# A twelve-stage perceiver: context rows fetched one phase earlier, waits for stores moved, scores placed ahead of the turn in one attention

## The chip, the core and the metric

The kernel runs as one program on one core of a Trainium2 chip. The metric is device time in microseconds, from launch to end, as the median of several runs. Engines are named as the profile names them: PE (matrix products; PEld is its weight load), DVE (vector), ACT (scalar), POOL, and SP, the queue that issues all DMAs of this kernel.

## What is computed

The state `x` has 64 batches of 32 tokens with 256 features; the context `ctx` has 64 batches of 257 rows. Four layers each add a cross attention, a self attention and a feed-forward block. The parts that the change touches:

```python
x = x + _L0_xattn_ref(_layernorm(x), ctx_1024, mask, ...)  # masked; inside it layer norms and an MLP
x = x + _L0_ffn_ref(_layernorm(x), ...)                    # 8 experts, 2 picked per token
x = x + _L1_xattn_ref(_layernorm(x), ctx_1024, ...)        # 16 heads, bias by relative position
x = x + _L1_ffn_ref(_layernorm(x), ...)                    # ends with 8 experts
x = x + _L2_xattn_ref(_layernorm(x), ctx_1024, ...)        # one head, 4 D features into W_qv
x = x + _L3_xattn_ref(_layernorm(x), ctx_1024, ctx_1024, fside, ...)  # one head, phi added
x = x + _L3_ffn_ref(_layernorm(x), ...)                    # 16 experts and 2 shared

# the heart of _L1_xattn_ref
logits = jnp.einsum('bhqd,bhkd->bhqk', q, k) * SCALE + bias
attn = jax.nn.softmax(logits, axis=-1)
out = jnp.einsum('bhqk,bhkd->bhqd', attn, v)
```

## The kernel before

**Phases.** The state stays on the chip as `x_T`, features on partitions. The program is a chain of some fifty phases (`phase`, line 71). Each is a block in which every engine runs its own written list of instructions; semaphores order them, and a phase ends only when all five engines have come to its end. So an SP that waits at the end of a phase holds back the first PE instruction of the next. Weights of a stage are put on a list, `core.pending`; the next `layer_norm` or `linears` issues them from SP and waits for all of them at its end (`load_pending`, line 414, one semaphore `loaded`). Where a `layer_norm` also projects (`jobs`), PE waits for the whole list before its first projection (line 170).

**Cross attention with 16 heads** (`cross_attention`, line 1062) runs twice: masked in layer 0, with a bias by position ("unmasked") in layer 1. It goes through the 64 batches, two in one pass of a hardware loop. In one step of batch b, PE turns p of b (`turn`, line 1250: eight 128x128 transposes into banks 4 and 5), makes the scores of b+1 (`scores`, into banks 0 to 3), the keys of b+2 (`keys`, into banks 4 and 5 again), the values of b+2 (`values`, bank 6), and the result of b (`results`, bank 7). DVE copies half of the turned p (`pt`, line 1404; ACT the other half), adds the bias to the scores and takes the maxima (`tops`, line 1367, in two halves of two lines each: sum L1377, maximum L1381), copies the keys of b+2 to `k_t` (line 1365) and closes b (`own`, four short instructions from L1387 on). ACT makes the exponentials from `neg`, the maxima. Two waits matter below:

```python
pe.wait_ge(k_ready, START + b + 1)                   # scores(b): the copied keys of b
pe.wait_ge(pt_dve, START + b - 1 ...)                # keys(b): banks 4 and 5 read out by the pt copies
```

**Single attention** (`cross_single`, line 1424) runs in layers 2 and 3. It takes four batches at a time, 16 groups, four buffers deep: SP fetches 1 MB of context rows and 4 KB of last rows for a group (lines 1468, 1470), PE transposes them (`item`, line 1479), and before its first transposes of a group it waits for them. The phases ahead of it are a `layer_norm` and, without any DMA, an elementwise step (in layer 3 a `linear` too).

**Experts.** `gates` (line 1689) makes the gate table, stores it to HBM from `gate_t`, and SP waits for the store at the end of the phase. The next phase, `experts_sum` (line 1813) or `experts_glu` (line 2040), fetches rows of it, broadcast to all partitions, as the first thing that SP does. `gates` itself has loaded the first expert's weights.

**Butterflies** (line 2776) work beside the MLP of layer 0 and store two folded weight matrices for layer 2; SP waits for both stores (`keep`, line 2911) at the end of that phase. The next phase is a `layer_norm`.

## Time and profile before

| | |
|---|---|
| median of 3 runs | 3485.16 us (3482.83 to 3487.09) |
| the profiled execution | 3492.1 us, span 3490.3 us |
| mean granted clock of PE | 0.915 of full |
| busy, share of the span | PE 86%, PEld 61%, DVE 57%, ACT 37%, POOL 13% |
| loop of the unmasked attention | about 1400 to 1780 us of the span |
| single attention, layers 2 and 3 | from 2257 and from 2704 us |
| starts of the expert stages | 990, 2106 and 3186 us |

All rows below come from the profiled execution. Times are microseconds from its start. The granted clock is the share of PE's full clock that the chip allows in a stretch; its two levels are 2.4 GHz (1.00) and 1.2 GHz (0.50). A timeline row gives, in square brackets, how long the engine stood idle before the instruction and what ended that.

### The profile page before, as it was taken

Reading aid. Unit: us, or ns where it says so; the run is one execution under the profiler, and the core shown is the slowest. Engines: PE = TensorE matmul, PEld = TensorE weight load, DVE = VectorE, ACT = ScalarE, POOL = GpSimd, SP = SyncE. Lnnn points to the kernel's source line nnn. Section 1 sums busy time; section 2 is a strip of 40 time slices with the busy share of each in tenths; the row PEclk is TensorE's granted clock in tenths of the full one; section 3 lists DMA queues with packets and bytes.
Section 4 is the critical chain, followed back from the end, with each engine's and each line's share of the span. In section 5 each row is a group of like instructions: output and inputs, shape, how many; then the busy total and the mean of one; then the engine's idle time right before and its main releaser. Section 6 shows DMA issues by size and latency. Waiting matters only on the chain. (4 is left out here: it accounts for less than half of the span.)

```text
span 3490.3 us, 95237 instructions
## 1 busy us (share of the span) xinstructions
PE 2994.0 (86%) x38563; PEld 2120.9 (61%) x38563; DVE 1995.8 (57%) x3663; ACT 1304.5 (37%) x2453; POOL 464.7 (13%) x736
## 2 busy tenths in 40 slices
PE   6779998986679998899986858798988989987999
PEld 3357774434467785777755436463565547775887
DVE  3556665845455554788855568653343455545665
ACT  2446663121144452555534330140252334423333
POOL 2223330010000000333313330000000000000000
PEclk8889999986789999999997979898999889998999
DMA  2021112300111110211100003240000520002342
GB/s 73 2 69 52 52 52 98 109 29 10 21 65 46 48 36 24 65 45 45 45 16 3 14 5 106 70 150 0 10 25 10 184 90 1 2 1 67 115 128 96
DMA packets 125855, 181.42 MB, mean 52 GB/s; under 512 B 19666, under 2 KB 94738, under 8 KB 121490
## 3 DMA queue, kind: packets, MB, share of 16 engines
q1 hardware_dynamic: 125620, 178.02, 16.7%
q8 instruction: 180, 2.95, 0.4%
q14 instruction: 55, 0.45, 0.0%
HBM read 171.21 MB, written 4.68 MB: 50 GB/s over the span
## 5 line engine op out<-in xcount | busy, mean ns | idle before, releaser
L117 PE MATMUL banks<-x_high,w_high 128*128 128x512 f32 x800 | 320.5, 401 | 39.0 <-DVEq L2032 12.9
L272 POOL TENSOR_TENSOR diag<-sb_ident,rstd 128x512 f32<-128x512 f32 x68 | 70.8, 1041 | 1930.7 <-DVE rstd L309 1930.7
L117 PE MATMUL banks<-x_low,w_high 128*128 128x512 f32 x800 | 316.2, 395 | 0.0
L117 PE MATMUL banks<-x_high,w_low 128*128 128x512 f32 x800 | 315.9, 395 | 0.0
L108 DVE TENSOR_TENSOR h_low<-h,h_high 128x512 fp32r<-128x512 f32 x232 | 159.7, 692 | 187.4 <-ACT h L1958 109.4
L232 ACT ACTIVATE sq<-cen 128x1024 f32<-128x1024 f32 x68 | 71.9, 1057 | 429.4 <-DVE cen L279 429.4
L117 PEld LDWEIGHTS banks<-x_high,w_high 128*128 128x128 f32 x800 | 152.8, 191 | 89.7 <-issue 18.2
L117 PE MATMUL banks<-ctx_high,w_high 128*128 128x258 f32 x512 | 159.0, 311 | 36.3 <-DVE pt L1404 18.2
L117 PEld LDWEIGHTS banks<-x_high,w_low 128*128 128x128 f32 x800 | 152.7, 191 | 33.3
L117 PEld LDWEIGHTS banks<-x_low,w_high 128*128 128x128 f32 x800 | 153.1, 191 | 29.1
L1256 PE MATMUL banks<-sb_ident,p 128*128 128x128 f32 x1024 | 140.4, 281 | 32.8 <-DVE k_t L1365 17.5
L1314 ACT ACTIVATE p<-p,neg 128x257 f32<-128x257 f32 x256 | 116.6, 503 | 120.9 <-DVE neg L1381 120.9
L1954 ACT ACTIVATE h_high<-banks,b 128x512 fp32r<-128x512 f32 x128 | 89.0, 695 | 186.2 <-PE banks L117 162.4
L1164 POOL TENSOR_TENSOR ctx_low<-ctx,ctx_high 128x514 fp32r<-128x514 f32 x128 | 153.8, 1202 | 30.4 <-ACT ctx_high L1331 26.7
L117 PE MATMUL banks<-ctx_low,w_high 128*128 128x258 f32 x512 | 147.2, 287 | 0.0
L117 PE MATMUL banks<-ctx_high,w_low 128*128 128x258 f32 x512 | 147.0, 287 | 0.0
L117 PEld LDWEIGHTS banks<-ctx_high,w_high 128*128 128x128 f32 x512 | 98.7, 193 | 67.9 <-issue 52.1
L1256 PEld LDWEIGHTS banks<-sb_ident,p 128*128 128x128 f32 x1024 | 111.0, 142 | 42.2 <-issue 22.1
L2009 DVE SCALAR_TENSOR_TENSOR y<-banks,b,gate 128x512 f32<-128x512 f32 x128 | 95.7, 747 | 66.9 <-PE banks L117 58.2
L1314 ACT ACTIVATE p<-banks,neg 128x257 f32<-128x257 f32 x256 | 100.8, 478 | 79.4 <-DVE neg L1381 79.4
L187 PE MATMUL banks<-sb_x_T,sb_mean_w 128*128 128x512 f32 x192 | 102.0, 668 | 29.8 <-PEq L78 29.8
L1365 DVE COPY k_t<-banks 128x514 f32<-128x514 f32 x128 | 88.2, 689 | 64.7 <-PE banks L117 64.7
(448 smaller groups left out, 7164.1 us busy)
## 6 DMA issues: line engine op xcount, KB each, us to landing
ctx<-in_ctx_t SPq DMA_DIRECT2D x128, 257.0 KB, 2.7
rows<-in_ctx SPq DMA_DIRECT2D x32, 1024.0 KB
gate<-scratch_gates SPq DMA_DIRECT2D x36, 512.0 KB, 4.0
gate<-scratch_gates SPq DMA_DIRECT2D x16, 1024.0 KB
w<-in_L_ffn_Wgu SPq DMA_DIRECT2D x36, 256.0 KB, 2.7
w<-in_L_ffn_w SPq DMA_DIRECT2D x16, 512.0 KB, 5.1
q<-in_L_ffn_up_weights SPq DMA_DIRECT2D x7, 1024.0 KB, 4.7
q<-in_L_ffn_down_weights SPq DMA_DIRECT2D x7, 1024.0 KB, 4.8
```

The source lines that it names most:

```text
L108: return nc.vector.tensor_tensor(low, x, high.bitcast(F32), ALU.subtract)
L117: ins = pe.matmul(to, w, x, start=(n == 0), stop=(n == last))
L187: ins = pe.matmul(core.psum[t % 2], core.mean_w[:, :], src[:, k, blk(t)], start=(k == 0), stop=(k == KC - 1))
L232: nc.scalar.activation(sq[:, t % 2, :, :], cen[:, :, blk(t)], ACT.Square).then_inc(squared, 1)
L272: nc.gpsimd.tensor_tensor(diag[:, t % 2, :, :], bcast(core.ident[:, :], 4), bcast(rstd[:, 4 * t:4 * t + 4], P, 2), ALU.mult).then_inc(diag ...
L1164: nc.gpsimd.tensor_tensor(ctx_low[j][:, :, 0:M], ctx_sb[j][:, :, :], ctx_high[j][:, :, 0:M].bitcast(F32), ALU.subtract).then_inc(lows, 1)
L1256: ins = pe.transpose(banks[:, 4 + u, r * P:(r + 1) * P], p[j][:, r, u * P:(u + 1) * P], core.ident[:, :])
L1314: ins = nc.scalar.activation(p[j][:, r, :], banks[:, r, 0:M] if masked else p[j][:, r, :], ACT.Exp, bias=neg[j][:, r:r + 1])
L1365: nc.vector.tensor_copy(k_t[j][:, :, :], banks[:, 4:6, 0:M]).then_inc(k_ready, 1)
L1954: nc.scalar.activation(h_high[:, t % 2, m, :], banks[:, m, :], ACT.Relu, bias=b1_sb[j][:, m:m + 1]).then_inc(h_highs, 1)
L2009: nc.vector.scalar_tensor_tensor(out=y[:, t % 2, m, :], in0=banks[:, y_at + 2 * (t % 2) + m, :], scalar=b2_sb[j][:, m:m + 1] if b2 is not ...
```

## The change

Four edits, with no arithmetic changed.

1. **Unmasked attention.** PE makes the scores of b+1 ahead of the turn of b, and the values of b+2 ahead of the keys of b+2. DVE does the first half of `tops(b + 1)` ahead of the `pt` copy of b, the second half after it. The masked attention keeps its order.
2. **Early rows.** `begin_rows` puts the rows of the first two groups on the pending list of the stage's `layer_norm`, into tiles that then serve as two of the four buffers; `cross_single` neither issues them nor waits for them.
3. **Gates.** SP no longer waits for the stored gate table in `gates`; it waits for it as its first step in `experts_sum` and `experts_glu`, on a semaphore `gates_kept` that is never cleared. `gate_t` moves to memory that outlives the phase.
4. **Butterflies.** The wait for the two stores moves from the end of the MLP's phase to SP's list in the `layer_norm` behind it.

```diff
@@ layer_norm
         load_pending(core, block, loaded)
+        if stores is not None:
+            @block.sync
+            def _(sp):
+                sp.wait_ge(*stores)
@@ cross_attention, PE
             def batch(b, j, ahead):
+                if not masked and ahead >= 1:
+                    scores(b + 1, 1 - j)
                 turn(b, j, ahead)
-                if ahead >= 1:
+                if masked and ahead >= 1:
                     scores(b + 1, 1 - j)
-                if masked and ahead >= 1:
                     values(b + 1, 1 - j)
+                elif ahead == 2:
+                    values(b + 2, j)
                 if ahead == 2:
                     keys(b + 2, j)
-                    if not masked:
-                        values(b + 2, j)
                 results(b, j)
@@ cross_attention, DVE (tops now does one half h)
             def batch(b, j, ahead):
+                if not masked and ahead >= 1:
+                    tops(b + 1, 1 - j, 0)
                 dve.wait_ge(p_turned, START + b + 1)
...
                 if ahead >= 1:
-                    tops(b + 1, 1 - j)
+                    if masked:
+                        tops(b + 1, 1 - j, 0)
+                    tops(b + 1, 1 - j, 1)
@@ new
+def begin_rows(core, sb, ctx_rows, groups):
+    begun = [(sb(f"rows_early{g}", P, 4, 2, D), sb(f"last_early{g}", 4, D)) for g in range(groups)]
+    for g, (rows, last) in enumerate(begun):
+        core.pending += [(rows[:, :, :, :], ctx_rows[4 * g:4 * g + 4, 0:2 * P, :].rearrange("b (p c) f -> p b c f", c=2)),
+                         (last[:, :], ctx_rows[4 * g:4 * g + 4, 2 * P, :])]
+    return begun
@@ cross_single
-        rows_sb, last_sb = sb("rows", P, 4, 2, D, n=DEEP), sb("last", 4, D, n=DEEP)
+        rows_sb = [r for r, _ in begun] + sb("rows", P, 4, 2, D, n=DEEP - len(begun))
+        last_sb = [r for _, r in begun] + sb("last", 4, D, n=DEEP - len(begun))
...
-                if n == 0:
-                    pe.wait_ge(rows_in[g % DEEP], START + 32 * (g // DEEP + 1))
+                if n == 0 and g >= len(begun):
+                    pe.wait_ge(rows_in[g % DEEP], START + 32 * (g // DEEP + (g % DEEP >= len(begun))))
@@ gates
-            sp.dma_start(gate_rows[0:E, :], gate_t[:, :]).then_inc(kept, 16)
-            sp.wait_ge(kept, START + 16 * (1 + shared))
+            sp.dma_start(gate_rows[0:E, :], gate_t[:, :]).then_inc(core.gates_kept, 16)
+            if shared:
+                sp.wait_ge(kept, START + 16 * shared)
@@ experts_sum; experts_glu likewise, ahead of its first fetch_gate
+            sp.wait_ge(core.gates_kept, 16 * core.gate_stores)
             for j in range(2):
                 fetch_rest(j, j)
@@ Butterflies.keep
-        queue.wait_ge(self.kept, 32)
@@ l0_xattn
-        mlp(core, xn, f1, fb1, f2, fb2, xn, aside=Butterflies(core, core.dram, scratch, q, o, mem))
-    layer_norm(core, xn, core.x, (g3, b3), add=core.x)
+        aside = Butterflies(core, core.dram, scratch, q, o, mem)
+        mlp(core, xn, f1, fb1, f2, fb2, xn, aside=aside)
+        layer_norm(core, xn, core.x, (g3, b3), add=core.x, stores=(aside.kept, 32))
@@ l2_xattn and l3_xattn
+    begun = begin_rows(core, sb, d["ctx"], 2)
     layer_norm(core, core.x, xn)
```

On PE in the unmasked loop, before: `v_tok,pt` is the result (L1269), `sb_ident,p` the turn (L1256), `k_t,q_pad` the scores (L1239), `ctx_high,w_high` a product of the keys, `w_high,ctx_low` one of the values.

```order
L117 MATMUL banks<-w_high_20,ctx_low_20 128x256
L1269 MATMUL banks<-v_tok_20,pt 32x17 x32
L1256 MATMUL banks<-sb_ident,p_20 128x128 x8
L1235 ISA
L1239 MATMUL banks<-k_t_20,q_pad_20 64x257 x8
L1201 REGISTER_ALU
L117 MATMUL banks<-ctx_high_20,w_high_20 128x258
```

The same place in the changed program (its line numbers are a few higher, 1274, 1261 and 1244 for the three):

```order
L118 MATMUL banks<-ctx_high_20,w_low_20 128x258
L1274 MATMUL banks<-v_tok_20,pt 32x17 x32
L1240 ISA
L1244 MATMUL banks<-k_t_20,q_pad_20 64x257 x8
L1261 MATMUL banks<-sb_ident,p_20 128x128 x8
L1226 REGISTER_ALU
L118 MATMUL banks<-w_high_20,ctx_high_20 128x256
```

Behind the result of one batch the scores now stand first, then the turn, then the values; the keys come last ahead of the next result.

On DVE in the same loop, before: `pt` is the copy of the turned p, `p_20` the sum of scores and bias, `neg_20` the negated maximum, `k_t_20` the copied keys, `whole_20` the first of the four closing steps.

```order
L1404 COPY pt<-banks 128x512
L1369 REGISTER_ALU
L1377 TENSOR_TENSOR p_20<-banks,bias 128x514
L1379 ISA
L1381 TENSOR_REDUCE neg_20<-p_20 128x2
L1377 TENSOR_TENSOR p_20<-banks,bias 128x514
L1379 REGISTER_ALU
L1381 TENSOR_REDUCE neg_20<-p_20 128x2
L1364 REGISTER_ALU
L1365 COPY k_t_20<-banks 128x514
L1387 TENSOR_TENSOR whole_20<-banks,tail_part_20 128x68
```

The changed program there:

```order
L1382 TENSOR_TENSOR p_20<-banks,bias 128x514
L1383 ISA
L1385 TENSOR_REDUCE neg_20<-p_20 128x2
L1408 REGISTER_ALU
L1410 COPY pt<-banks 128x512
L1382 TENSOR_TENSOR p_20<-banks,bias 128x514
L1383 REGISTER_ALU
L1385 TENSOR_REDUCE neg_20<-p_20 128x2
L1370 REGISTER_ALU
L1371 COPY k_t_20<-banks 128x514
L1391 TENSOR_TENSOR whole_20<-banks,tail_part_20 128x68
```

One sum and one maximum now stand ahead of the `pt` copy; the copied keys and the closing steps keep their places.

On SP, the expert stage of layer 0, before (`gate_t` is the table in SBUF, `bank1_6` the store's semaphore, `b_0_16` a bias of an expert):

```order
L1753 DMA scratch_gates<-gate_t 8x2048 [waits bank1_5,bank1_7]
L78 UNCONDITIONAL_BRANCH [waits bank1_6]
L1867 UNCONDITIONAL_BRANCH [waits barrier_Pool_Activation_PE_DVE_SP_release]
L1875 DMA b_0_16<-in_L_ffn_b 128x4
L1877 DMA b_0_16<-in_L_ffn_b 128x2
L1878 DMA gate_16<-scratch_gates 128x2048
```

And in the changed program:

```order
L1775 DMA scratch_gates<-gate_t 8x2048 [waits bank1_5,bank1_7]
L79 UNCONDITIONAL_BRANCH
L1890 UNCONDITIONAL_BRANCH [waits barrier_Pool_Activation_PE_DVE_SP_release]
L1898 DMA b_0_16<-in_L_ffn_b 128x4 [waits gates_kept]
L1900 DMA b_0_16<-in_L_ffn_b 128x2
L1901 DMA gate_16<-scratch_gates 128x2048
```

The wait on the store moved past the end of the phase and the barrier, onto the first fetch of the next phase.

## Rows read from the trace of the kernel before

**Rows 1.** Windows, unmasked loop: us, busy (x) per engine, PEclk, DMA share, GB/s.

```profile
1410.00:1770.00 360.00, 331.26 (x6830) 283.12 (x6829) 290.27 (x606) 211.31 (x427) 126.82 (x244) 1.00 0.17 44
```

**Rows 2.** Timeline, PE, there: start, us, line, operation [idle before <-releaser].

```profile
1599.05 1.09 PE L1256 MATMUL banks<-sb_ident,p 128*128 128x128 f32 x8 [0.32 <-issue]
1600.07 0.69 PE L1239 MATMUL banks<-k_t,q_pad 32*64 32x257 f32 x16
1601.10 0.36 PE L117 MATMUL banks<-ctx_high,w_high 128*128 128x258 f32 x1 [0.34 <-DVE pt L1404]
...
1604.13 0.74 PE L1269 MATMUL banks<-v_tok,pt 128*32 128x17 f32 x64
1604.80 1.09 PE L1256 MATMUL banks<-sb_ident,p 128*128 128x128 f32 x8
...
1610.83 1.09 PE L1256 MATMUL banks<-sb_ident,p 128*128 128x128 f32 x8 [0.32 <-issue]
```

**Rows 3.** Timeline of DVE in the first of these batches.

```profile
1600.26 0.69 DVE L1404 COPY pt<-banks 128x512 f32<-128x512 f32 x1 [0.43 <-PE banks L1256]
1600.87 0.69 DVE L1377 TENSOR_TENSOR p<-banks,bias 128x514 f32<-128x514 f32 x1
...
1602.20 0.68 DVE L1377 TENSOR_TENSOR p<-banks,bias 128x514 f32<-128x514 f32 x1
```

**Rows 4.** Timeline of PE in the masked attention's loop.

```profile
340.68 0.69 PE L1239 MATMUL banks<-k_t,q_pad 32*64 32x257 f32 x16
341.16 0.64 PE L1246 MATMUL banks<-hid,sb_ones 1*64 1x257 f32 x16
...
343.83 0.74 PE L1269 MATMUL banks<-v_tok,pt 128*32 128x17 f32 x64
344.89 1.09 PE L1256 MATMUL banks<-sb_ident,p 128*128 128x128 f32 x8 [0.32 <-DVE k_t L1365]
...
349.08 0.74 PE L1269 MATMUL banks<-v_tok,pt 128*32 128x17 f32 x64
350.03 1.06 PE L1256 MATMUL banks<-sb_ident,p 128*128 128x128 f32 x8 [0.21 <-DVE k_t L1365]
```

**Rows 5.** Waits of SP: line <- releaser: us, times, longest.

```profile
SPq L78 <- DMA scratch_w_down<-fly_down: 4.0, 1, 4.0
```

**Rows 6.** Windows, from the butterflies to the next layer norm.

```profile
702.00:704.00 2.00, 0.93 (x1) 0.50 (x2) 0.00 (x0) 0.00 (x0) 0.00 (x0) 0.56 0.04 13
```

**Rows 7.** Timeline of PE, the first products of two layer norms.

```profile
703.07 6.64 PE L187 MATMUL banks<-xn,sb_mean_w 128*128 128x512 f32 x8 [5.38 <-PEq L78]
...
2651.13 3.67 PE L187 MATMUL banks<-sb_x_T,sb_mean_w 128*128 128x512 f32 x8 [1.18 <-PEq L78]
```

**Rows 8.** Timeline, SP and PE, start of layer 2's single attention.

```profile
2256.63 0.38 SPq L1468 DMA_DIRECT2D rows<-in_ctx  x1
...
2261.86 3.76 PE L1492 MATMUL banks<-sb_ident,rows 128*128 128x128 f32 x16 [10.23 <-DMA last<-in_ctx]
```

**Rows 9.** Timeline, SP and PE, start of layer 3's single attention.

```profile
2704.45 0.38 SPq L1468 DMA_DIRECT2D rows<-in_ctx  x1
...
2710.79 3.76 PE L1492 MATMUL banks<-sb_ident,rows 128*128 128x128 f32 x16 [7.56 <-DMA last<-in_ctx]
```

**Rows 10.** Windows of that start; timeline, PE, first projection of its layer norm.

```profile
2710.00:2715.00 5.00, 4.06 (x18) 3.29 (x18) 0.41 (x1) 2.42 (x4) 0.00 (x0) 0.50 1.00 375
...
2664.95 3.60 PE L177 MATMUL banks<-xn,Wq 128*128 128x512 f32 x8
```

**Rows 11.** Waits of SP's queue for the stored gates.

```profile
SPq L78 <- DMA scratch_gates<-gate_t: 6.4, 3, 2.2
```

**Rows 12.** Timeline, the three expert stages: first reader of the gates.

```profile
995.90 0.69 ACT L1954 ACTIVATE h_high<-banks,b 128x512 fp32r<-128x512 f32 x1 [18.19 <-DMA gate<-scratch_gates]
...
2111.20 0.75 DVE L2009 SCALAR_TENSOR_TENSOR y<-banks,b,gate 128x512 f32<-128x512 f32 x1 [8.67 <-DMA gate<-scratch_gates]
...
3191.25 0.69 DVE L2230 TENSOR_TENSOR unit<-act_g,banks 128x512 f32<-128x512 f32 x1 [8.34 <-PE banks L117]
```

More of the change, by code:

```diff
@@ L1365, in keys, with tops @@
                 nc.vector.tensor_copy(k_t[j][:, :, :], banks[:, 4:6, 0:M]).then_inc(k_ready, 1)
[L1367 removed]
+            def tops(b, j, h):
                 dve.wait_ge(scores_ready, START + b + 1)
@@ L1372, in tops @@
                     dve.wait_ge(p_turned, START + b - 1)
[L1373 to L1381 removed]
+                two_rows = slice(2 * h, 2 * h + 2)
+                s = banks[:, two_rows, 0:M]
+                if not masked:
+                    nc.vector.tensor_tensor(p[j][:, two_rows, :], s, bias[:, two_rows, :], ALU.add).then_inc(summed, 1)
+                    dve.wait_ge(summed, START + 2 * b + h + 1)
+                    s = p[j][:, two_rows, :]
+                nc.vector.tensor_reduce(neg[j][:, two_rows], s, AX, ALU.max, negate=True).then_inc(topped, 1)
             def own(b, j):
@@ L1418, in _, with cross_single @@
             keys(0, 0)
-            tops(0, 0)
+            tops(0, 0, 0)
+            tops(0, 0, 1)
             keys(1, 1)
             loop(dve, batch)
-def cross_single(core, q, out, ctx_rows, row_w, row_src, row_bias, phi=None, phi_w=None, tops=None, product=None):
+def begin_rows(core, sb, ctx_rows, groups):
[4 more added lines that the diff above has]
+    return begun
+def cross_single(core, q, out, ctx_rows, row_w, row_src, row_bias, phi=None, phi_w=None, tops=None, product=None,
+                 begun=()):
     nc = core.nc
@@ L1686, in _, with gates @@
                 take(g)
-def gates(core, x, parts, w, bias, gate_rows, experts, first, shared=0, aside=(), split=True):
+def gates(core, x, parts, w, bias, gate_rows, gate_t, experts, first, shared=0, aside=(), split=True):
     nc = core.nc
@@ L3360, in l2_xattn @@
                         for k in range(KC)])
-    cross_single(core, q, hat, d["ctx"], w_sim, xn, b_sim[:, 0:1], tops=tops, product=xn)
+    cross_single(core, q, hat, d["ctx"], w_sim, xn, b_sim[:, 0:1], tops=tops, product=xn, begun=begun)
     context_mean(core, xn, tops, mixed)
```

37 lines of the change are left out of this document (17 added, 20 removed).

## Prediction

> **What bounds the kernel now.** I read the page first: PE is busy 86% of the span, so work that is taken off another engine counts only where PE waits for it. Then the waits, for the places where PE stands still, and then timelines of just the places that the diff touches. The reader is to see two kinds of place.
>
> The first is the loop of the unmasked attention, where PE is busy 331.26 of 360 us at full clock [rows 1]. Its timeline [rows 2] shows the steps of a batch end to end: turn to scores 1.02 us (1599.05 to 1600.07), scores to first key product 1.03 (1600.07 to 1601.10, of which 0.34 is a wait for DVE's `pt` copy), keys and values 3.03 (1601.10 to 1604.13), result to the next turn 0.67 (1604.13 to 1604.80). That is 5.75 us a batch. The second batch of a pass takes 6.03 (1604.80 to 1610.83), because the hardware loop goes round behind it. A mean batch takes 5.89 us. So PE loses about 0.34 + 0.28/2 us a batch, 62 times.
>
> The second kind are starts of phases, where one DMA holds everybody. PE idles until context rows have landed at the start of both single attentions [rows 8, 9]; SP holds the end of a phase for 4.0 us at the butterflies [rows 5] and for 6.4 us in three goes at the gates [rows 11].
>
> **The change, part by part.**
>
> *The unmasked loop.* No instruction is added or removed; four move. On PE the new order is scores(b+1), turn(b), values(b+2), keys(b+2), result(b). The 0.34 us wait should go: between the turn and the keys now stand the values, 1.5 us of products that need neither `pt` copy. What is late next is the copy of the keys. Scores(b+2) now come straight behind the result and need `k_t` of b+2, whose keys ended just before that result; before, values stood in between. The masked loop has this very dependence already, since its turn waits for the same copy, and shows the price: result to next turn takes 0.95 us (349.08 to 350.03), and 1.06 where the loop goes round (343.83 to 344.89), both ended by `k_t` [rows 4]. So going round costs 0.11 there and not 0.28, since the wait covers it.
>
> The new batch is then: scores to turn, 0.53, taken from the 0.48 us that scores need before the next product follows when nothing waits (340.68 to 341.16 [rows 4]) plus 0.05 for the change of tile shape; turn 1.02; values and keys 3.03; result to scores 0.95. That is 5.53 us, and 5.64 where the loop goes round.
>
> DVE has a chain of its own of nearly the same length. Half of `tops` takes 1.33 us (1600.87 to 1602.20) and the `pt` copy 0.69 [rows 3]. Counted from the start of the scores: 0.69 for them and 0.12 to reach DVE (the turn ended at 1600.14, the copy began at 1600.26), then 1.33, then 0.69, then 0.15 back to PE (the copy ended at 1600.95, the keys began at 1601.10). The keys may begin at 2.98. PE comes to them at 0.53 + 1.02 + 1.5 = 3.05. With 0.07 us between the two chains, some batches will lose a little to the other one, so I take 5.65 as the mean. The gain is 62 x (5.89 - 5.65) = 15 us. The bounds: nothing, if the key copy's wait eats all, and 24 us at 5.50.
>
> *Butterflies.* SP's last work in that phase is the issue of the second store; then it waits 4.0 us, alone. That wait moves to a `layer_norm` in which SP has nothing else to do and which lasts far longer (another one's first projection came 13.8 us behind its first product [rows 7, 10]), so it is hidden: -4.0 us. If that cover were gone it would cost the same 4.0 again. Behind it the clock counts. Before, PE stood idle for 5.38 us and the granted clock fell in that gap, to a mean of 0.56 between 702 and 704 [rows 6]; its first eight products took 6.64 us against 3.67 at full clock in another layer norm after a gap of 1.18 us [rows 7]. With the wait gone the gap is about 1.4 us, and I take the full difference: -3.0. Together -7.0, between -4 and -7.
>
> The Trainium skill, "TensorE: Matmul & The Clock Gate", section "What's actually happening", says that the watch over PE's activity runs freely and does not restart with the program, so that the moment of a change of level differs from run to run. By it the 3.0 us could stay lost although the gap is short, and this term would be 4.0; the rows of the two layer norms stand for the shorter gap at full clock, and I go by them.
>
> *Early rows, layer 2.* SP issued the first rows at 2256.63 and PE's first transposes began at 2261.86 [rows 8]. With the rows there, PE can begin about 0.2 us behind SP's first step: -5.0. The 2 MB now load beside the `layer_norm`, which does not project and waits for them only at its end. Below, 3: if PE's half-clock stretch after the gap shifts against the work; above, 8.
>
> *Early rows, layer 3.* The same start lasts from 2704.45 to 2710.79 [rows 9], so -6.1. PE's gap shrinks with it from 7.56 to about 1.5 us, so I expect the level to hold as in [rows 7]. Before, the stretch behind the gap ran at 0.50, with PE busy 4.06 of 5 us [rows 10]; at full clock up to half of the 4.06 comes back: -2.0. Together -8.1, between -5 and -12. The price to look for: this `layer_norm` projects, and its first projection waits for the whole pending list, now with the rows in it. Seven loads go out first. The first 1 MB landed 5.2 us behind its issue in layer 2 [rows 8], the second cannot take longer than as much again, and the projection began 13.8 us behind the first product of the phase [rows 7, 10]. With some 4.7 us for the seven issues (estimate, from 0.38 us an issue [rows 8] and one stall) the rows are there 7 to 15 us behind the start: most likely no cost, at worst 1.5 us.
>
> *Gates.* Each of the three waits ended its phase 2.1 to 2.2 us late [rows 11]. But the first fetch of the next phase still follows the store, so only a stage whose first wait is not for the gates gains all of it [rows 12]. In layer 3 the first reader waits for PE: -2.1. In layer 1 it waits for the gates, whose fetch only loses the barrier ahead of it, about an issue's length of 0.38 us [rows 8]: -0.4. In layer 0 ACT waits for the gates, but PE fills its four banks 2.1 us sooner meanwhile: between -0.4 and -2.1, I take -1.3. Together -3.8, between 0 and -6.4.
>
> *The sum.* 15 + 7.0 + 5.0 + 8.1 + 3.8 = 38.9 us. The profiled execution took 3492.1 us, of which its span is 3490.3; from it the changed kernel would take 3453.2. The median of the runs lies 6.9 us lower, at 3485.16, and I predict for that: 3446.3.
>
> **Rivals.**
>
> *The loop gains nothing.* The wait for `k_t` takes the whole place of the wait for `pt`, plus the loop's turn-round. For it: both chains above end within 0.07 us of each other, and any extra hand-over of 0.24 us eats the gain. Against it: the masked loop, with two more groups of instructions on PE, runs 5.14 us a batch (344.89 to 350.03). The rest stays: 3485.2 - 23.9 = 3461.3.
>
> *The clock gives nothing back.* The level falls at the butterflies and in layer 3 although the gaps are shorter. The 3.0 and the 2.0 us go: 3485.2 - 33.9 = 3451.3. Against it: the other layer norm of [rows 7], at full clock behind a gap of 1.18 us. The section of the Trainium skill named above would allow this case.
>
> *The clock gives more.* If the start in layer 2, where 16 transposes took the same 3.76 us as in layer 3 [rows 8, 9], runs at full clock too, half of that comes back, 1.9 us, and the loop at 5.55 us a batch gives 6 more: 3438.
>
> *Slower.* DVE becomes the bound of the loop. In its list the `pt` copy now stands behind half of `tops`, and the keys stand behind the copy. If that half, 1.33 us, came fully onto the path in each batch, because DVE is still closing the batch before when the scores are ready, the loop would take 62 x 1.33 = 82 us more, less the 23.9 of the rest: 3544. It decides from 23.9/62 = 0.39 us a batch above today's 5.89. Against it: on today's numbers DVE is only 0.07 us from the path on the good side.
>
> *It does not do what it says.* Layer 3's projection waits for the early rows longer than the start gains, above 6 us. The bound above is 1.5; even so the sum would stand at 33.
>
> **How the numbers follow.** The sum as forecast, with its inner bounds: 0.60. The loop gains nothing: 0.20. Clock gives nothing: 0.06. Clock and loop give more: 0.10. Slower: 0.04. The predicted time is the forecast's, 3446. Its inner bounds (loop 9 to 20, butterflies 4 to 7, rows 10 to 16, gates 2 to 5) give 3438 to 3456; the range takes in the loop's rival at 3461 and part of the upper one: 3434 to 3463. A measurement of this kernel can tell about 0.2%, 7 us, from no change. All cases but one are faster by more: 0.95; the slower rival splits into same 0.02 and slower 0.03.
>
> **What would show it.** In the loop: keys begin without a wait for `pt`, scores wait for `k_t`, and turns follow each other at 5.65 us on average; at 5.89 the first rival holds. If DVE's copied keys end ahead of the result but the keys wait for `pt`, DVE is the bound. At the layer norm behind the butterflies, eight products in 3.7 us. In both single attentions, no idle time that a DMA of rows ended. In layer 3's layer norm, no wait of the first projection for a DMA. In the expert stages, PE's first product 2 us closer to the store. I am wrong if stages that the diff does not touch move by more than a few us, or if the loop's batch lies outside 5.5 to 5.9.

## Result and profile after

The changed kernel took 3454.84 us (median of four runs, 3452.81 to 3458.90) beside 3483.99 us of the kernel before on the same chip (3476.39 to 3487.09): a ratio of 0.9918, 95% interval 0.9905 to 0.9932. A second comparison gave 3457.21 beside 3489.92 us, 0.9908 (0.9891 to 0.9924). So the gain is 29 to 33 us, where 38.9 was forecast; 3446 had been predicted, and 3434 to 3463 holds the result. The profiled execution of the changed kernel took 3456.12 us, its span 3454.3 (before: 3492.1 and 3490.3).

The total can't say which term was off, but SP's queue can: each stage begins with a load of its own. The time from one such load to the next is the stage, and the kernels of the experiments give each stage several times, with its part of the change and without. The stage behind the butterflies, for instance, runs from the second store to the next layer's first load, 25.38 us (timeline of SP, changed kernel):

```profile
700.93 0.37 SPq L2942 DMA_DIRECT2D scratch_w_down<-fly_down  x1
...
726.31 0.37 SPq L426 DMA_DIRECT2D W_qv<-in_L_attn_W_qv  x1
```

| stage, us | without its part (kernels) | with it (kernels) | mean difference | forecast |
|---|---|---|---|---|
| unmasked attention, from its first tail load | 410.48 to 411.28 (3) | 404.53 to 406.48 (4) | -5.8 | -15 |
| second store to next load | 32.41, 32.50 (2) | 25.38 to 25.39 (11) | -7.1 | -7.0 |
| layer 2's single attention | 218.34 to 220.11 (3) | 209.22 to 216.20 (10) | -5.2 | -5.0 |
| layer 3's single attention | 192.56 to 193.39 (3) | 181.94 to 188.75 (11) | -8.2 | -8.1 |
| gates, layer 0, store to next stage | 363.78 to 364.65 (3) | 363.00 to 365.36 (11) | -0.6 | -1.3 |
| gates, layer 1, store to next stage | 128.37 to 130.63 (3) | 127.23 to 130.08 (11) | -1.4 | -0.4 |
| gates, layer 3, store to end | 305.68 to 307.37 (3) | 304.84 to 306.76 (11) | -1.5 | -2.1 |

A kernel whose own experiment alters a stage is left out of that stage's row. The differences add up to 29.8 us, which agrees with the 29 and 33 of the two comparisons. The butterflies, both single attentions and the gates together are within 0.4 us of the forecast, and the loop is not. Only the first two rows are that sharp: the two attentions spread over 7 us between kernels, and the gates' ranges without and with the change overlap, so a closeness of 0.4 us is in part luck there. A stage that the diff doesn't touch, layer 0's self attention, ran 216.02, 216.21 and 220.18 us in the three kernels without the moved store wait and 212.99 to 218.07 in the eleven with it, 3.2 less in the mean, which belongs to none of the terms; PE's granted clock there has a mean of 0.60 from 840 to 940 us, before and after. So two single profiles (36.0 us between the spans here) say less than the table.

**The loop after.** Windows of the unmasked loop (columns as in [rows 1]), at full clock as before:

```profile
1402.00:1762.00 360.00, 332.70 (x6866) 289.23 (x6869) 297.62 (x614) 213.36 (x432) 127.83 (x247) 1.00 0.16 44
```

Timeline of PE over two batches, one pass of the hardware loop; it answers to [rows 2]:

```profile
1588.16 0.69 PE L1244 MATMUL banks<-k_t,q_pad 32*64 32x257 f32 x16 [0.43 <-DVE k_t L1371]
...
1591.02 0.28 PE L118 MATMUL banks<-w_high,ctx_low 128*128 128x256 f32 x1
1591.40 0.36 PE L118 MATMUL banks<-ctx_high,w_high 128*128 128x258 f32 x1
...
1593.02 0.74 PE L1274 MATMUL banks<-v_tok,pt 128*32 128x17 f32 x64
1594.12 0.69 PE L1244 MATMUL banks<-k_t,q_pad 32*64 32x257 f32 x16 [0.36 <-DVE k_t L1371]
1594.74 1.09 PE L1261 MATMUL banks<-sb_ident,p 128*128 128x128 f32 x8
1595.59 0.37 PE L118 MATMUL banks<-w_high,ctx_high 128*128 128x256 f32 x1
...
1596.97 0.28 PE L118 MATMUL banks<-w_high,ctx_low 128*128 128x256 f32 x1
1597.09 0.34 PE L118 MATMUL banks<-ctx_high,w_high 128*128 128x258 f32 x1
...
1598.69 0.74 PE L1274 MATMUL banks<-v_tok,pt 128*32 128x17 f32 x64
1599.86 0.69 PE L1244 MATMUL banks<-k_t,q_pad 32*64 32x257 f32 x16 [0.43 <-DVE k_t L1371]
```

And DVE there (answering to [rows 3]):

```profile
1589.24 0.69 DVE L1382 TENSOR_TENSOR p<-banks,bias 128x514 f32<-128x514 f32 x1 [0.41 <-PE banks L1244]
...
1590.57 0.68 DVE L1410 COPY pt<-banks 128x512 f32<-128x512 f32 x1
...
1593.13 0.69 DVE L1371 COPY k_t<-banks 128x514 f32<-128x514 f32 x1 [0.56 <-PE banks L118]
...
1594.91 0.69 DVE L1382 TENSOR_TENSOR p<-banks,bias 128x514 f32<-128x514 f32 x1
...
1596.24 0.68 DVE L1410 COPY pt<-banks 128x512 f32<-128x512 f32 x1
...
1598.80 0.69 DVE L1371 COPY k_t<-banks 128x514 f32<-128x514 f32 x1 [0.55 <-PE banks L118]
```

The reader is to see a ring. In the second batch scores start at 1594.12, DVE's sum 0.79 later, its `pt` copy at 2.12, the keys at 2.97, the copy of the keys at 4.68, the next scores at 5.74: each step begins as the one before it lets it, on two engines in turn. There is a second way from the copied keys to the sum, just as long: DVE closes the batch before, which ends at 1594.85, the scores end at 1594.81, and the sum begins at 1594.91. From 1593.13 to 1598.25 DVE does not stand idle. In the first batch DVE starts 1.08 behind the scores instead of 0.79 (its idle time before the sum is 0.41 us), and most of the 0.29 comes out again at the keys, which begin 0.38 behind the last value product where 0.12 is usual (1596.97 to 1597.09 in the second batch). Over the whole loop the copies of the keys follow each other after 5.63 and 6.03 us in turn, 5.83 on average. Before they took 5.76 and about 6.05.

**The other places after.** The first products of the layer norm behind the butterflies (timeline of PE, answering to [rows 7]):

```profile
701.82 3.67 PE L192 MATMUL banks<-xn,sb_mean_w 128*128 128x512 f32 x8 [1.32 <-PEq L79]
```

The granted clock there (windows, answering to [rows 6]), at the upper of its two levels:

```profile
702.00:704.00 2.00, 2.00 (x5) 0.84 (x5) 0.19 (x1) 0.00 (x0) 0.00 (x0) 1.00 0.99 348
```

The starts of the two single attentions, layer 2 and then layer 3, with layer 3's first projection between them; they answer to [rows 8 to 10]:

```profile
2242.36 3.73 PE L1514 MATMUL banks<-sb_ident,rows_early 128*128 128x128 f32 x16 [5.05 <-PEq L79]
...
2642.64 3.67 PE L182 MATMUL banks<-xn,Wq 128*128 128x512 f32 x8 [0.27 <-DMA last_early<-in_ctx]
...
2681.13 1.06 PE L1514 MATMUL banks<-sb_ident,rows_early 128*128 128x128 f32 x8 [1.26 <-PEq L79]
2682.43 1.15 PE L1514 MATMUL banks<-sb_ident,rows_early 128*128 128x128 f32 x8 [0.24 <-ACT ctx L1595]
```

No transpose waits for a DMA any more. Layer 3's sixteen transposes now run at full clock (granted clock 1.00), layer 2's do not (0.50): there PE still idles for 5.05 us, while DVE and the phase change finish what comes ahead. The first gate readers of the three expert stages ([rows 12]):

```profile
989.21 0.69 ACT L1978 ACTIVATE h_high<-banks,b 128x512 fp32r<-128x512 f32 x1 [17.65 <-PE banks L118]
...
2096.07 0.75 DVE L2033 SCALAR_TENSOR_TENSOR y<-banks,b,gate 128x512 f32<-128x512 f32 x1 [7.61 <-DMA gate<-scratch_gates]
...
3156.00 0.69 DVE L2255 TENSOR_TENSOR unit<-act_g,banks 128x512 f32<-128x512 f32 x1 [6.56 <-PE banks L118]
```

The first of these rows misleads. It names PE's product that ended last before it, the fourth of four banks; the code lets ACT start on the first bank, whose products end at 984.91, and on the gates. The fetch of the gates, before and after, and the same reader in a second trace of the changed kernel, where the fetch was issued at 983.53:

```profile
990.86 0.43 SPq L1878 DMA_DIRECT2D gate<-scratch_gates  x1
...
984.17 0.43 SPq L1901 DMA_DIRECT2D gate<-scratch_gates  x1
...
988.90 0.69 ACT L1978 ACTIVATE h_high<-banks,b 128x512 fp32r<-128x512 f32 x1 [18.08 <-DMA gate<-scratch_gates]
```

ACT starts 5.04 us behind that issue before (990.86 to 995.90) and 5.04 after (984.17 to 989.21): layer 0 still waits for the gates.

### The profile page after: what moved, and what is told of

It reads as the page before. It is cut to its first block and busy times, and to the rows that moved or that the text cites. A ratio compares the mean times of both kernels' runs of the same rounds, so it can differ in the third digit from the quotient of the medians.

```text
span 3454.3 us, 95296 instructions
## 1 busy us (share of the span) xinstructions
PE 2985.4 (86%) x38563; PEld 2112.5 (61%) x38563; DVE 1998.7 (58%) x3663; ACT 1304.7 (38%) x2453; POOL 464.9 (13%) x736
## 3 DMA queue, kind: packets, MB, share of 16 engines
q8 instruction: 180, 2.95, 0.3%
HBM read 171.21 MB, written 4.68 MB: 51 GB/s over the span
## 5 line engine op out<-in xcount | busy, mean ns | idle before, releaser
L192 PE MATMUL banks<-sb_x_T,sb_mean_w 128*128 128x512 f32 x192 | 101.9, 667 | 29.9 <-PEq L79 29.4
L1346 ACT COPY pt<-banks 128x512 f32<-128x512 f32 x128 | 75.2, 587 | 112.7 <-PE banks L1261 112.7
```

The lines of the kernel that those rows point to most:

```text
L192: ins = pe.matmul(core.psum[t % 2], core.mean_w[:, :], src[:, k, blk(t)], start=(k == 0), stop=(k == KC - 1))
L1346: nc.scalar.copy(pt[:, 0, :, :], banks[:, 4, :].rearrange("p (r w) -> p r w", r=4)).then_inc(pt_act, 1)
```

## Experiments

### Do the parts add up?

First the loop's edit alone, on the kernel before. On PE, and with the two lines on DVE that put half of `tops` ahead of the `pt` copy:

```diff
             def batch(b, j, ahead):
+                if not masked and ahead >= 1:
+                    scores(b + 1, 1 - j)
                 turn(b, j, ahead)
-                if ahead >= 1:
+                if masked and ahead >= 1:
                     scores(b + 1, 1 - j)
-                if masked and ahead >= 1:
                     values(b + 1, 1 - j)
+                elif ahead == 2:
+                    values(b + 2, j)
                 if ahead == 2:
                     keys(b + 2, j)
-                    if not masked:
-                        values(b + 2, j)
```

> The kernel before with the unmasked loop's part of the change alone. Theory (read from the trace of the changed kernel, where key copies follow each other after 5.63 and 6.03 us in turn): a ring of five steps bounds a batch, scores, half of the sum and maximum on DVE, pt copy, keys, copy of the keys, scores again. The loop then gains about 0.07 us a batch, 4 to 5 us, and 2 us at its ends: 6.5 us less than before in all, and the same two periods as in the changed kernel. Rival: the loop's own gain is the 15 us of the prediction, and something else in the changed program (more semaphores, moved code) costs it 8 us again: then this kernel is 13 to 16 us faster than before and its periods are near 5.53 and 5.64.

Measured: 3482.11 beside 3490.19 us, 0.9976 (0.9967 to 0.9986), so 8 us less (5 to 12 by the interval); the stage took 406.48 us; copies of the keys after 5.63 and 6.03 us.

Then the changed kernel with this same diff taken back, on PE and on DVE, and all else kept:

> The changed kernel with the unmasked loop put back as before; early rows and moved waits stay. Theory, by the stages of the two traces: butterflies and layer norm -7, layer 2's single attention -5, layer 3's -8 to -11, the three gates together -4 to -6: 24 to 29 us less than before, and the loop back at 5.76 and 6.05 us a batch. Rival: the parts share a gain (the clock's level carries over from one to the next), then this kernel is less than 20 us faster than before.

Measured: 3461.57 beside 3490.19 us, 0.9920 (0.9897 to 0.9943), so 28.6 us less (20 to 36 by the interval); the loop back at 5.76 and about 6.05, 411.28 us for its stage. The two gains make 36.7, within these intervals what the whole change brings, so no loss from putting the parts together is seen. The loop's small gain is its own: the rival with 13 to 16 us falls.

### Does DVE's order matter?

The changed kernel, with DVE's half ahead of the `pt` copy put back behind it:

```diff
             def batch(b, j, ahead):
-                if not masked and ahead >= 1:
-                    tops(b + 1, 1 - j, 0)
                 dve.wait_ge(p_turned, START + b + 1)
...
                 if ahead >= 1:
-                    if masked:
-                        tops(b + 1, 1 - j, 0)
+                    tops(b + 1, 1 - j, 0)
                     tops(b + 1, 1 - j, 1)
```

> The changed kernel with DVE's part of the loop edit undone: both halves of sum and maximum behind the pt copy again, PE's new order kept. Theory: from the scores' start, the turn ends after 1.6 us, the pt copy after 2.4, the four sums and maxima after 5.0, the copy of the keys after 5.7, and the next scores start at 6.0: DVE bounds, 6.0 to 6.2 us a batch instead of 5.83, 10 to 22 us more than the changed kernel. Rival: DVE's order does not matter, since PE's wait is for the key copy alone: within 3 us of the changed kernel.

Measured: 0.9947 (0.9929 to 0.9965), 3469.91 us beside 3486.93; the stage took 415.07 us, 10.4 more than in the changed kernel and 4 more than before. Copies of the keys follow after 5.94 and 6.02 us. Timeline of DVE, and the next scores on PE:

```profile
1595.50 0.68 DVE L1371 COPY k_t<-banks 128x514 f32<-128x514 f32 x1
...
1596.43 0.69 PE L1244 MATMUL banks<-k_t,q_pad 32*64 32x257 f32 x16 [0.77 <-DVE k_t L1371]
```

The copy of the keys has no idle time before it: DVE comes to it straight from the last maximum, and PE waits 0.77 us. PE's order alone makes the loop slower than before; it pays only together with DVE's part of the edit. DVE's part on PE's old order was not run.

### Is it the length of the key copy?

The copy in two halves in the unmasked attention, each as soon as its products are done (`HALVES` is 2 there); scores of the second half wait for the second copy:

```diff
-                dve.wait_ge(k_made, START + b + 1)
-                nc.vector.tensor_copy(k_t[j][:, :, :], banks[:, 4:6, 0:M]).then_inc(k_ready, 1)
+                for m in range(0, KC, KC // HALVES):
+                    dve.wait_ge(k_made, START + HALVES * b + m // (KC // HALVES) + 1)
+                    part = slice(m, m + KC // HALVES)
+                    nc.vector.tensor_copy(k_t[j][:, part, :], banks[:, 4 + m:4 + m + KC // HALVES, 0:M])\
+                      .then_inc(k_ready, 1)
```

> The changed kernel, with the copy of the keys in the unmasked attention cut in two: DVE copies the first half of the features as soon as its products are done, while PE makes the second half, and scores of the first half wait for it alone. Theory (ring through the copy of the keys): the copy after the last key product shrinks from 0.69 to about 0.39 us, PE's wait for k_t of 0.31 to 0.43 us falls to under 0.1, the periods to about 5.3 and 5.65 us: 15 to 22 us less than the changed kernel. Rival 1: DVE bounds, and one more instruction a batch costs it 0.1 us: 0 to 6 us more than the changed kernel. Rival 2: the wait is not the copy's length but the hand-over between engines: within 5 us of the changed kernel.

Measured: 0.9908 (0.9887 to 0.9929), the ratio of the changed kernel itself; the stage took 403.71 us, 1 less. My theory missed by 14 us or more. The wait for `k_t` is gone, but the time is not. Timeline of PE, scores of two batches, and of DVE between them:

```profile
1594.61 0.80 PE L1248 MATMUL banks<-k_t,q_pad 32*64 32x257 f32 x16
...
1594.77 0.23 DVE L1398 TENSOR_TENSOR whole<-banks,tail_part 128x68 f32<-128x68 f32 x1 [0.33 <-PE banks L1278]
...
1595.51 0.24 DVE L1409 STREAM_TRANSPOSE o_st<-om 128x64 f32<-128x64 f32 x1
1595.70 0.69 DVE L1389 TENSOR_TENSOR p<-banks,bias 128x514 f32<-128x514 f32 x1
...
1600.69 0.78 PE L1248 MATMUL banks<-k_t,q_pad 32*64 32x257 f32 x16 [0.46 <-issue]
```

The scores come 0.70 us behind the start of the result (at 1593.91), not 1.10 to 1.17, but DVE is still closing the batch before, four steps that wait for that result: its sum starts 1.09 behind the scores, not 0.79. Where the loop goes round, PE waits 0.46 us for its own next instruction, which the wait for `k_t` had covered. The closing steps of the batches follow each other after 5.57 and 6.03 us: the long batch has not moved at all.

### The turn of the hardware loop

Four batches instead of two in a pass of the unmasked loops (`U` is 4 there, 2 in the masked one):

```diff
-            with eng.Fori(0, B // 2 - 1) as r:
-                for j in range(2):
-                    batch(2 * r + j, j, 2)
+            with eng.Fori(0, (B - 2) // U) as r:
+                for j in range(U):
+                    batch(U * r + j, j % 2, 2)
```

> The changed kernel, with four batches instead of two in a pass of the unmasked attention's hardware loops. Theory (of the two periods in turn, 5.63 and 6.03 us, the long one holds the loop's turn: DVE starts its sum 1.08 us behind the scores' start instead of 0.79 there, and PE has 0.46 us of its own once nothing covers it): only one batch in four is long, 5.73 us on average instead of 5.83, 6 us less than the changed kernel. Rival 1: the long batch belongs to one of the two sets of buffers, every other batch stays long, no difference. Rival 2: the longer body costs more at its turn, the gain is lost or negative.

Measured: 0.9886 (0.9864 to 0.9909), 3446.35 us; the stage took 397.75 us, 6.9 less than in the changed kernel. Timeline of DVE, copies of the keys over a pass:

```profile
1580.32 0.69 DVE L1375 COPY k_t<-banks 128x514 f32<-128x514 f32 x1 [0.55 <-PE banks L118]
1586.35 0.69 DVE L1375 COPY k_t<-banks 128x514 f32<-128x514 f32 x1 [0.55 <-PE banks L118]
1591.97 0.69 DVE L1375 COPY k_t<-banks 128x514 f32<-128x514 f32 x1 [0.55 <-PE banks L118]
...
1603.21 0.69 DVE L1375 COPY k_t<-banks 128x514 f32<-128x514 f32 x1 [0.55 <-PE banks L118]
```

6.03 once, then 5.62 three times (the last two make 11.24): 5.72, as the theory has it. The long batch belongs to the loop's turn, not to a set of buffers.

### DVE out of the ring

Both halves of `pt` copied by ACT, in one copy, and the waits for DVE's half taken away with it:

```diff
-                nc.scalar.copy(pt[:, 0, :, :], banks[:, 4, :].rearrange("p (r w) -> p r w", r=4)).then_inc(pt_act, 1)
+                if masked:
+                    nc.scalar.copy(pt[:, 0, :, :], banks[:, 4, :].rearrange("p (r w) -> p r w", r=4)).then_inc(pt_act, 1)
+                else:
+                    nc.scalar.copy(pt[:, :, :, :].rearrange("p u r w -> p u (r w)"), banks[:, 4:6, :]).then_inc(pt_act, 1)
```

> The changed kernel, with both halves of the pt copy of the unmasked loop on ACT, as one copy, and none on DVE. Theory of the ring: the keys no longer wait for DVE, so the loop's turn on DVE (0.29 us) falls off the ring and the long batch shrinks from 6.03 to about 5.75 us, the short one stays near 5.6, where PE is bound: 5.68 on average, 8 to 10 us less than the changed kernel, and the scores still wait 0.3 to 0.4 us for the key copy. Rival: the copy on ACT takes about 1.05 us and holds the keys and the exponentials: no gain, or up to 10 us more.

Measured: 0.9880 (0.9858 to 0.9901), 3445.89 us; the stage took 396.97 us, 7.7 less than in the changed kernel; copies of the keys after 5.59 and 5.78 us. The short batch stays, the long one loses 0.25, and PE still waits for the key copy, 0.31 and 0.48 us. So the late start of DVE reaches PE through the `pt` copy.

> The changed kernel with three edits of the unmasked loop together: pt copied on ACT, the key copy in two halves, four batches a pass. Theory: each takes one link out of the ring (DVE's pt copy, half of the key copy, three of four turns of the loop), which one by one uncovers the next; together PE's own work is left, about 5.35 us a batch and 0.4 more once in four: 5.45, 20 to 25 us less than the changed kernel. Rival: ACT or DVE bounds near 5.7 and the three give no more than the best of them alone, under 12 us.

Measured, the last three edits together: 0.9850 (0.9823 to 0.9878), 3433.67 us beside 3486.93; the stage took 382.79 us, 21.9 less than in the changed kernel, more than the 1.0, 6.9 and 7.7 of the single edits make together. The closing steps follow each other after 5.31 us three times and 5.86 once. The windows of the loop show that PE's own work is left, 293.87 of 300 us:

```profile
1410.00:1710.00 300.00, 293.87 (x6158) 261.53 (x6157) 240.56 (x551) 211.32 (x385) 113.09 (x220) 1.00 0.17 48
```

That is the ring shown link by link: half of the key copy alone is worth 1 us, and together with the edits that take the other links away it counts.

### The same for the masked loop

The three edits, with the key copy in halves and four batches a pass wherever there is a loop:

```diff
-        HALVES = 1 if masked else 2
+        HALVES = 2
...
-            U = 2 if masked else 4
+            U = 4
```

> The kernel of the three loop edits, with the halves of the key copy and four batches a pass in the masked attention too (its pt copy stays on both engines). Theory: the masked loop's turn of p waits 0.21 to 0.35 us for the key copy in each batch, and the loop's turn is under that wait; half of the copy in advance takes most of it, four batches a pass take three of four turns that it uncovers: 0.25 us a batch, some 15 us less than with the three edits in the unmasked loop alone, so 38 to 42 us less than the changed kernel. Rival: DVE, with two more steps a batch, bounds the masked loop near 5.1 us a batch: within 5 us of the three edits alone.

Measured: 3435.98 us beside 3489.92, 0.9835 (0.9814 to 0.9856), the same as with the three edits alone within the intervals. The rival's time holds, its reason does not: DVE stands idle several times in each batch, 0.25 to 0.48 us each time. Timeline of PE in the masked loop, a turn of `p`, the first product of the keys and the turn four batches after the first, and of POOL between them:

```profile
331.84 1.09 PE L1270 MATMUL banks<-sb_ident,p 128*128 128x128 f32 x8 [0.37 <-issue]
...
338.18 1.20 POOL L1174 TENSOR_TENSOR ctx_low<-ctx,ctx_high 128x514 fp32r<-128x514 f32 x1
339.44 0.39 PE L118 MATMUL banks<-ctx_high,w_high 128*128 128x258 f32 x1
...
352.37 1.09 PE L1270 MATMUL banks<-sb_ident,p 128*128 128x128 f32 x8 [0.37 <-issue]
```

No turn waits for the keys any more, yet four batches take 20.53 us, 5.13 each, where [rows 4] show 5.14 for one of the two kinds of batch. The keys wait for `ctx_low`, which POOL makes in the same batch (in the unmasked loop one batch ahead): from its end to their first product it is 0.05 or 0.06 us in each of 17 batches from 330 to 430 us, and as little in the 19 of the kernel before. What the turn no longer waits, the keys now wait. A kernel with POOL's step earlier was not run.

And with ten a pass:

```diff
-            U = 4
+            U = 10
```

> The same with ten batches a pass in both loops. Theory of the loop's turn: a long batch costs about 0.45 us more in the unmasked loop, now six times instead of fifteen: 4 us less there, 2 to 4 in the masked loop, 5 to 8 us less than with four a pass. Rival: a body of ten batches costs more at its turn, and as much or more is lost.

Measured: 3502.61 us beside 3489.92, 1.0033 (1.0019 to 1.0048): 67 us more than with four a pass. My theory missed, the rival holds, and by far more than it said. PE at one turn of the unmasked loop:

```profile
1617.91 1.23 PE L1253 MATMUL banks<-k_t,q_pad 32*64 32x257 f32 x10 [4.01 <-issue]
1620.77 1.13 PE L1253 MATMUL banks<-k_t,q_pad 32*64 32x257 f32 x6 [1.63 <-issue]
```

Nine batches of a pass take 5.3 to 5.5 us and the tenth 13.3 to 14.4. For 5.64 us of it PE waits for nothing but its own instructions (4.01 and 1.63). Most of the rest is the clock, which falls behind that idle time (windows, granted clock 0.51): eight transposes behind it take 1.97 us, where a batch before they take 1.09.

```profile
1617.90:1622.00 4.10, 2.46 (x17) 0.87 (x18) 0.00 (x0) 0.00 (x0) 0.00 (x0) 0.51 0.02 4
```

The page's queues (packets, MB, share) show what is moved meanwhile. The instruction queue, first with four a pass in both loops:

```profile
q8 instruction: 188, 3.08, 0.4%
```

And with ten a pass in both:

```profile
q8 instruction: 314, 5.14, 0.6%
```

### The clock behind the butterflies

The 7.0 us hold two things, SP's wait and PE's clock. The kernel before, with its wait, and PE busy during it:

```diff
                 aside.products(pe, "down", lambda pe, k: pe.wait_ge(h_ready, START + NB * HC - 3 + k))
+                pe.wait_ge(y_taken, START + (NB - 1) * KC)
+                for n in range(10):
+                    pe.matmul(core.psum[4], core.mean_w[:, :], h[:, 1, n % HC, :], start=True, stop=True)
```

> The kernel before (SP's wait of 4.0 us at the end of the butterflies' phase stays) with ten products of 128x512 more on PE behind the last butterfly product, into a bank that nobody reads any more, so that PE is idle about 1 us instead of 5.4. Theory of the clock: the level holds, the eight products of the next layer norm take 3.7 us instead of 6.6, and the stage from the second store to the next phase's first load is 3 us shorter, 29.4 instead of 32.4. Rival: what PE did before the gap is not what sets the level here; the eight products stay above 6 us and the stage at 32.4.

Measured, SP's wait for the second store:

```profile
SPq L78 <- DMA scratch_w_down<-fly_down: 4.1, 1, 4.1
```

And the timeline of PE behind it:

```profile
707.78 3.67 PE L187 MATMUL banks<-xn,sb_mean_w 128*128 128x512 f32 x8 [0.41 <-PEq L78]
```

The eight products (as the trace counts them; a product of the program shows as two) take 3.67 us behind the same wait of 4.1, at a granted clock of 1.00 where the kernel before has 0.55. From the first of them to the next stage's load it is 24.50 us (707.78 to 732.28), 27.47 before (703.07 to 730.54): 2.97 us are the clock's. The stage as a whole took 33.05, not 29.4, since the ten products are twenty in the trace and ran 8.75 us, twice what I had sized, beyond the wait's end; that part of the expectation missed.

The same in the changed kernel, in the gap that stays in layer 2. `warm` counts products that nobody reads, one behind the layer norm's last on PE and three beside DVE's steps:

```diff
-    layer_norm(core, core.x, xn)
+    layer_norm(core, core.x, xn, warm=1)
...
-                        for k in range(KC)])
+                        for k in range(KC)], warm=3)
```

> The changed kernel with four products of 128x512 more on PE, which nobody reads, one behind the last product of layer 2's first layer norm and three beside DVE's two steps after it, so that PE is idle in pieces of about 1 us and not for 5.05 us ahead of the single attention. Theory of the clock: the level holds, the first sixteen transposes take 2.4 us instead of 3.7, and the first scores end 1.5 us sooner, counted from the first transpose. Rival: the level falls there all the same, or the transposes wait for ACT's copies and nothing is gained.

Measured in layer 2, the first transposes and the scores of the first group:

```profile
2239.19 1.06 PE L1516 MATMUL banks<-sb_ident,rows_early 128*128 128x128 f32 x8 [0.51 <-PEq L79]
2240.49 1.14 PE L1516 MATMUL banks<-sb_ident,rows_early 128*128 128x128 f32 x8 [0.24 <-ACT ctx L1597]
...
2243.10 1.08 PE L1535 MATMUL banks<-ctx,q 128*32 128x257 f32 x16
```

Sixteen transposes in 2.4 us at a granted clock of 1.00, scores 3.91 us behind the first transpose and not 5.61 (2242.36 to 2247.97 in the changed kernel). That is the 1.7 us at the place; the stage took 211.30 us, inside the 209 to 216 that it takes without the edit, so for the total nothing is shown. This kernel and the one with the filled gap ran once each; only their traces are read.

> The changed kernel itself on the chip of this call, for comparison with the two versions beside it. Theory, from the stages of the eight traces so far: 31 to 36 us less than before, butterflies and layer norm 25.4 us, unmasked stage 404 us, layer 3's single attention between 182 and 187 us, as the clock falls. Rival: the gain of the first comparison, 29 us, is the whole of it, and the stages shift against each other.

Measured: 32.7 us less than before, butterflies 25.39, unmasked stage 404.81, layer 3's single attention 185.56. The expectation's 31 to 36 holds.

## Why the prediction was right or wrong

**The loop: right sign, term too large by 9.2 us.** Of the four steps that were added up to a batch, three fit in sum: 0.53, 1.02 and 3.03 make 4.58, and the short batch has 0.62, 0.85 and 3.10, 4.57. (The 0.05 for a change of tile shape in the 0.53 is shown by no run; the whole step measured 0.62 and 0.63.) The fourth, 0.95 from the result to the scores, was mis-sized: it measured 1.10 and 1.17. It was taken from the masked loop, where the same copy lets the turn go [rows 4]. From the copy's end to the first product the turn takes 0.15 and 0.27 us there (349.88 to 350.03, 344.62 to 344.89), the scores take 0.30 and 0.37 here (1593.82 to 1594.12, 1599.49 to 1599.86), and 0.25 in most batches of the kernel with four a pass.

A right size would not have saved the sum, though. With the key copy in halves the scores come 0.70 behind the result, and the batches still take 5.57 and 6.03 us. The step that failed is DVE's chain: the prediction counted it from the scores on and took DVE to be free then. Between the result and the sum DVE still has the closing steps of the batch before, which were put at nothing; in that run they begin at 1594.77 and the sum at 1595.70. So the ring closes through DVE as well as through the scores, and PE's path of 5.53 us is shorter than both.

The other miss is a step that was not there: DVE's list has a turn of the loop of its own. The prediction compared the two chains, 2.98 and 3.05 us, and took 0.07 for lost batches; in the short batch that was right (the `pt` copy ends at 1596.92 and with 0.15 to PE allows the keys at 2.95; they begin at 2.97), in the long one DVE is 0.29 late and the keys start at 3.24. Rival 1 named one link, `k_t` in the place of `pt`, but it takes only a part: 5.83 us a batch lies between the 5.65 forecast and the 5.89 of the rival. The slower rival named the other, DVE still closing the batch before, and overpriced it: with DVE's old order the loop is slower than before, as the experiment showed, by 4 us and not by the 82 of that rival.

**The total: right although the loop was wrong.** The loop's own bounds, 9 to 20 us, do not hold the measured 5.8. The total lies inside the range even so, since the other four terms came near and the range is wider than the loop's miss. The inner bounds, added up, give 3437 to 3460 and not 3438 to 3456.

**Butterflies: right, both parts.** 4.0 us for the wait and 3.0 for the clock were forecast, 7.1 came, and the filled gap gave 2.97 for the clock alone. The doubt taken from the Trainium skill, "TensorE: Matmul & The Clock Gate", section "What's actually happening", did not come true here: eleven kernels have 25.38 or 25.39 us. The section says that the moment of a change shifts; that a short gap could be enough to lose the level was my own step.

**Layer 2: right.** PE's gap went from 10.23 to 5.05 us, 5.18 less, with 5.0 forecast. The rival in which this start runs at full clock too did not happen, and the experiment shows why: the remaining gap, not the rows, keeps the clock low. That the stage's mean of -5.2 comes so near is luck, with 7 us between kernels; the gap is the reading to go by.

**Layer 3: right, with one reading wrong.** The gap went from 7.56 to 1.26 us, 6.3 less, and the transposes from 3.76 to 2.45 (2681.13 to 2683.58), 1.3 less. With what follows, the stages give -8.2 for the forecast -8.1. I had taken it as most likely that the first projection waits for no DMA; it waits 0.27 us here, inside the 1.5 allowed.

**Gates: right in sum, not in its parts.** PE's first product came 2.0 to 2.2 us closer to the store in all three stages (990.27 - 987.08 = 3.19 before, 981.99 - 980.83 = 1.16 after in layer 0), as forecast. But the fetch of the gates follows the store only 0.44 to 0.46 us sooner (3.78 before, 990.86 - 987.08, and 3.34 after, 984.17 - 980.83, in layer 0), and in layers 0 and 1 the first reader waits for that fetch. So layer 0 gained 0.6, near its lower bound, and not 1.3: PE's earlier start fills the banks and helps nobody. Layer 1 gained 1.4 and not 0.4: its first reader begins 7.52 us behind the store and not 8.58, 0.46 by the earlier issue and 0.60 by the fetch itself (5.27 us from issue to reader, then 4.67); why that was shorter is open. Layer 3 gained 1.5 and not 2.1: its first reader waits for PE and begins 1.78 us sooner (8.32 behind the store, then 6.54). Together 3.5 for 3.8, each part uncertain by about 1 us.

**The cover.** SP now waits 3.7 us for the second store inside the layer norm, beside PE's products, and nothing is lost by it. It waits 1.6 to 1.8 us for the stored gates ahead of each expert stage's first fetch; in layers 0 and 1 that wait stays on the way to the first reader.

## What to carry over

A wait that is removed uncovers the next link of the same ring: write the whole ring down, around all engines and back to the instruction it began with, with each engine's own turn of the loop in it, before a gain is taken from one wait. Count an engine's chain from the moment when it is free, not from the moment when its input is ready. A hand-over is priced from the instruction that will wait, not from another that waits for the same signal. A row's releaser is the event that came last; whether the instruction waited for it, the code says. For edits worth a few microseconds, compare stages by their first loads: one of 25 us repeated to 0.01 us where totals of the same kernel moved by 6 and more. Stages with PE at half clock in them moved by 7 us from kernel to kernel.

## What the runs showed of the hardware

A hardware loop's turn is not free on PE and on DVE, and its price depends on the body: 0.4 to 0.55 us a turn with two or four batches (6.03 for 5.62, 5.86 for 5.31), 8 to 9 us with ten (13.3 to 14.4 for 5.3). With ten, 5.64 us of a turn are PE's wait for instructions, and the instruction queue moves 314 packets instead of 188. The Trainium skill, "Runtime: NRT & Kernel Launch", section "Instruction fetch mechanics", says that a taken branch to code that the engine no longer holds must first fetch it; the rows with ten agree, and they add the price. The lower clock behind the wait, 0.51, adds most of the rest.

The level of the clock behind a gap is not the same each time. In layer 3 the linear behind the first layer norm came after a gap of 4.93 us before and 5.02 after, with the same 32 products, and took 16.90 us in one profile and 15.69 in the other:

```profile
2686.34 16.90 PE L353 MATMUL banks<-q,Wk 128*128 x32 [4.93 <-ACTq L358]
...
2664.18 15.69 PE L358 MATMUL banks<-q,Wk 128*128 x32 [5.02 <-ACTq L363]
```

In the same place other kernels had 15.54 to 16.62. The clock section named above, by which the watch over PE runs on its own, would explain such a spread; that it does so here is argued, not shown.
